# ACT instead of DVE applies the norms ahead of the scan and the gates

**Profiler page.** The page is one execution under the profiler, slowest core; times in us unless marked ns, Lnnn a source line. Parts: engine busy times, 40 slices in busy tenths (PEclk is TensorE's granted clock), DMA queues, the critical chain, the costliest instruction groups (busy, mean ns, idle before and its releaser), DMA issues.

```text
span 798.8 us, 7242 instructions
## 1 busy us (share of the span) xinstructions
PE 626.3 (78%) x2265; PEld 346.4 (43%) x2265; DVE 531.0 (66%) x1140; ACT 198.9 (25%) x387; POOL 105.9 (13%) x119
## 2 busy tenths in 40 slices
PE   4668999879997587998887997634766699877566
PEld 2334456535563444554454554311352344432254
DVE  7665477155993738998659998599958445442355
ACT  1101212226341153331263230532101132221100
POOL 3010202300001000001000010000000345551200
PEclk9999999999998699999999999558877999987889
DMA  9901000209001056000091010598170289997397
GB/s 324 351 13 47 21 6 27 100 22 369 32 0 60 0 212 224 1 34 26 2 346 56 1 40 20 212 335 239 50 217 33 66 262 335 325 287 216 96 403 307
DMA packets 46537, 114.21 MB, mean 143 GB/s; under 512 B 5220, under 2 KB 31973, under 8 KB 45989
## 3 DMA queue, kind: packets, MB, share of 16 engines
q1 hardware_dynamic: 38740, 94.74, 35.0%
q0 software_dynamic: 5456, 16.91, 6.5%
q10 hardware_dynamic: 2304, 2.10, 0.8%
HBM read 84.11 MB, written 29.62 MB: 142 GB/s over the span
## 4 chain that ended last, share of the span: by engine, by line
PE 41%; DVE 36%; DMA 8%; issue 6%; ACT 5%; SPq 3%; POOL 0%; DVEq 0%; POOLq 0%; ACTq 0%
DVE scan_area L1186 8%; PE gate_ps L660 6%; PE up_ps L660 5%; DVE scan_area L1182 4%; DVE scan_area L1189 4%; PE misc_ps L632 4%; PE gate_ps L788 4%; DMA front_area<-in_wd 4%; DMA bc<-part_rows 3%; PE misc_ps L677 3%; PE turn_ps L611 3%; DVE work L1258 3%; PE misc_ps L759 3%; DVE keep L1256 3%; DVE sig L1126 2%
## 5 line engine op out<-in xcount | busy, mean ns | idle before, releaser
L660 PE MATMUL gate_ps<-big,front_area 128*128 x160 | 88.9, 684 | 2.7 <-ACT front_area L841 1.7
L660 PE MATMUL up_ps<-big,front_area 128*128 x160 | 79.3, 620 | 0.0
L1186 DVE TENSOR_TENSOR_SCAN scan_area<-scan_area 128x1024 f32<-128x1024 f32 x32 | 73.3, 2292 | 3.3
L677 PE MATMUL misc_ps<-big,front_area 128*128 x320 | 72.7, 380 | 2.8 <-issue 1.8
L1126 DVE SCALAR_TENSOR_TENSOR sig<-sig,gate_ps 128x512 f32<-128x512 f32 (+1 forms) x52 | 35.6, 684 | 58.0 <-ACT sig L877 57.8
L710 PE MATMUL ssm_ps<-scan_area,ident 128*128 128x512 f32 x128 | 62.8, 626 | 12.7 <-DVE scan_area L1189 12.7
L677 PEld LDWEIGHTS misc_ps<-big,front_area 128*128 128x128 f32 x320 | 60.5, 190 | 19.1 <-issue 11.9
L877 ACT ACTIVATE sig<-gate_ps 128x512 f32<-128x512 f32 (+1 forms) x52 | 30.9, 594 | 134.4 <-PE up_ps L660 85.4
L660 PEld LDWEIGHTS up_ps<-big,front_area 128*128 128x128 f32 x160 | 33.2, 207 | 44.1 <-issue 44.1
L941 ACT ACTIVATE scan_area<-scan_area,a_col 128x511 f32<-128x511 f32 x64 | 42.1, 714 | 38.8 <-DVE scan_area L1186 36.9
L611 PE MATMUL turn_ps<-ident,front_area 128*128 128x128 f32 x208 | 33.2, 290 | 21.3 <-DVE front_area L1037 10.2
(11 more groups left out here) (201 smaller groups left out, 931.0 us busy)
## 6 DMA issues: line engine op xcount, KB each, us to landing
bc<-bc_dram SPq DMA_DIRECT2D x4, 4096.0 KB, 13.4
part_rows<-zeros SPq DMA_DIRECT2D x16, 768.0 KB, 16.5
big<-in_wgu SPq DMA_DIRECT2D x15, 704.0 KB
front_area<-in_wgu SPq DMA_DIRECT2D x9, 704.0 KB
big<-part_rows SPq DMA_DIRECT2D x8, 768.0 KB, 10.0
big<-in_wd SPq DMA_DIRECT2D x15, 352.0 KB
scan_area<-in_wgu SPq DMA_DIRECT2D x6, 704.0 KB
front_area<-part_rows SPq DMA_DIRECT2D x5, 768.0 KB, 22.0
```

The lines of the kernel that those rows point to most:

```text
L660: mm = pe.matmul(bank[:], xs_t[:, k, j, :], gu0[:, expert_of[b, j], k, g, half * 512:(half + 1) * 512], start=(k == 0), stop=(k == K - 1))
L677: mm = pe.matmul(misc_ps[:, 0:D], h0_t[:, half, c * P:(c + 1) * P], dn0[:, expert_of[b, j], half * 4 + c, :], start=(half == 0 and c == 0) ...
L1186: nc.vector.tensor_tensor_scan(buf.rearrange(flat), d_a[:, g % 2, :, :].rearrange(flat), buf.rearrange(flat), 0.0, ALU.mult, ALU.add).then ...
```

**Starting point.**

| what | value |
|---|---|
| time, median of 3 runs | 805.14 us (803.31 to 812.79) |
| profiled execution | 800.5 us, span 798.8 us |
| PE busy | 626.3 us, 78% |
| DVE busy | 531.0 us, 66% |
| ACT busy | 198.9 us, 25% |
| POOL busy | 105.9 us, 13% |
| chain that ended last | PE 41%, DVE 36%, DMA 8%, issue 6%, ACT 5% |

**Reference program.**

```python
def _layernorm(x, axis=-1, eps=1e-05):
    m = jnp.mean(x, axis=axis, keepdims=True)
    v = jnp.var(x, axis=axis, keepdims=True)
    return (x - m) / jnp.sqrt(v + eps)

x = x + attention(_layernorm(x))          # layer 0
x = x + two_experts(_layernorm(x))
x = x + scan(_layernorm(x))               # layer 1: delta, exp, associative scan over 512 steps
x = x + experts_64_top6(_layernorm(x))    # gates by softmax, and a shared expert
...
```

**Modification.** For the norms of the scan and of the gates, DVE stops after the inverse root r and writes one more column, minus mean times r. ACT applies `x * r + column` to the four tiles, in its share of `ssm_in` and `gates_in`, ahead of its copies of the turned tiles. PE waits for ACT's four operations. The waits that guard the buffers move with the writer. The norms of the attention and of the first experts are not touched.

```diff
 LN = 3 * J + 3 + 3 * NEWTON
+LN_PAIR = LN - J + 1
...
             def ssm_in(b, _):
                 pe.wait_ge(w_ssm_loaded, 16 * 5)
-                pe.wait_ge(ln_steps[2], (b + 1) * LN)
+                pe.wait_ge(ln_applied[2], (b + 1) * J)
                 turn_tiles(xn_s, J)
...
             def gates_in(b, _):
                 pe.wait_ge(w_tail_loaded, 16 * 5)
-                pe.wait_ge(ln_steps[3], (b + 1) * LN)
+                pe.wait_ge(ln_applied[3], (b + 1) * J)
                 turn_tiles(xf, J)
...
+            def apply_norm(n, b, dst):
+                act.wait_ge(ln_steps[n], (b + 1) * LN_PAIR)
+                for j in range(J):
+                    nc.scalar.activation(dst[:, j, 0:D], x_res[:, b * J + j, :], ACT.Identity,
+                                         bias=ln_w[n][:, 1, j:j + 1], scale=ln_w[n][:, 2, j:j + 1]
+                                         ).then_inc(ln_applied[n], 1)
+
             def ssm_in(b, _):
...
+                wait_from_one(act, group_summed, b * GROUPS)
+                apply_norm(2, b, xn_s)
                 move_tiles(back_t, J)
...
             def gates_in(b, _):
+                wait_from_one(act, table_stored, b * 16)
+                apply_norm(3, b, xf)
                 move_tiles(gate_t, J)
...
-            def norm(n, b, dst):
+            def norm(n, b, dst=None):
...
+                if dst is None:
+                    wait_from_one(dve, ln_applied[n], b * J)
...
+                if dst is None:
+                    stt(out=t, in0=mv[:, :, 0], scalar=-1.0, in1=r, op0=ALU.mult, op1=ALU.mult).then_inc(s, 1)
+                    return
                 for j in range(J):
                     ts(dst[:, j, 0:D], x_res[:, b * J + j, :], mv[:, j, 0:1], r[:, j:j + 1],
                        ALU.subtract, ALU.mult).then_inc(s, 1)
...
             def ssm_norm(b, _):
-                wait_from_one(dve, group_summed, b * GROUPS)
-                norm(2, b, xn_s)
+                norm(2, b)
...
             def gates_in(b, _):
-                wait_apart(dve, passed["dve"], (table_stored, b * 16))
-                norm(3, b, xf)
+                norm(3, b)
```

More of the change, by code:

```diff
@@ L299, in build @@
         ln_steps = [sem(f"ln_steps{i}") for i in range(4)]
+        ln_applied = {i: sem(f"ln_applied{i}") for i in (2, 3)}
         attn_steps = sem("attn_steps")
@@ L1009, in wide @@
                 return ap.unsqueeze(2).broadcast_to([P, ap.shape[1], n])
-            def norm(n, b, dst):
+            def norm(n, b, dst=None):
                 s, w, mv = ln_steps[n], ln_w[n], ln_mv[n]
+                steps = LN if dst is not None else LN_PAIR
+                if dst is None:
+                    wait_from_one(dve, ln_applied[n], b * J)
                 for j in range(J):
                     nc.vector.bn_stats(ln_st[n][:, j, :], x_res[:, b * J + j, :]).then_inc(s, 1)
-                wait_apart(dve, passed["dve"], (s, b * LN + J))
+                wait_apart(dve, passed["dve"], (s, b * steps + J))
@@ L1017, in norm @@
                 for j in range(J):
                     nc.vector.bn_aggr(mv[:, j, :], ln_st[n][:, j, :]).then_inc(s, 1)
-                dve.wait_ge(s, b * LN + 2 * J)
+                dve.wait_ge(s, b * steps + 2 * J)
                 ts(w[:, 0, :], mv[:, :, 1], EPS, None, ALU.add).then_inc(s, 1)
-                dve.wait_ge(s, b * LN + 2 * J + 1)
+                dve.wait_ge(s, b * steps + 2 * J + 1)
                 v, t, r = (w[:, row, :] for row in range(3))
                 ts(t.bitcast(I32), v.bitcast(I32), 1, None, ALU.logical_shift_right).then_inc(s, 1)
-                dve.wait_ge(s, b * LN + 2 * J + 2)
+                dve.wait_ge(s, b * steps + 2 * J + 2)
@@ L1027, in norm @@
                 ts(r.bitcast(I32), t.bitcast(I32), -1.0, float(HALF_EXPONENT), ALU.mult, ALU.add).then_inc(s, 1)
                 for step in range(NEWTON):
-                    dve.wait_ge(s, b * LN + 2 * J + 3 + 3 * step)
+                    dve.wait_ge(s, b * steps + 2 * J + 3 + 3 * step)
                     tt(t, r, r, ALU.mult).then_inc(s, 1)
-                    dve.wait_ge(s, b * LN + 2 * J + 4 + 3 * step)
+                    dve.wait_ge(s, b * steps + 2 * J + 4 + 3 * step)
                     stt(out=t, in0=t, scalar=-0.5, in1=v, op0=ALU.mult, op1=ALU.mult).then_inc(s, 1)
-                    dve.wait_ge(s, b * LN + 2 * J + 5 + 3 * step)
+                    dve.wait_ge(s, b * steps + 2 * J + 5 + 3 * step)
@@ L1034, in norm @@
                     stt(out=r, in0=t, scalar=1.5, in1=r, op0=ALU.add, op1=ALU.mult).then_inc(s, 1)
-                dve.wait_ge(s, b * LN + 2 * J + 3 + 3 * NEWTON)
+                dve.wait_ge(s, b * steps + 2 * J + 3 + 3 * NEWTON)
+                if dst is None:
+                    stt(out=t, in0=mv[:, :, 0], scalar=-1.0, in1=r, op0=ALU.mult, op1=ALU.mult).then_inc(s, 1)
+                    return
                 for j in range(J):
```

**Forecast.** Bound in turn by scan chains on DVE and, between them, a program-order chain through PE, ACT and DVE. Delays less the 1 us credit gave 10.7; with some 2 slack, about +8.5 on 805.14: 813.5 us, range 804 to 820.

**Effect.** The changed kernel takes 823.34 us, median of 4 runs (818.2 to 827.91), against 806.02 us before (803.31 to 812.79): ratio 1.02, 95% interval 1.0111 to 1.0289. It is slower; whether by more than 2%, the interval leaves open. The profiled execution took 822.1 us, its span 820.4 us against 798.8.

The account below looks back on a forecast made before the run.

Parts of the forecast that it names:

- ACT's squares in the third gates: Third batch's gates: ACT must apply the norm, let PE turn and copy before it reaches the scan's squares; +3.5 us.
- the second gates would pay: Second batch's gates: the application waits for bias operations ending at 401.93, moving PE's next product to about 405.7; +2.5 us.
- one norm would hide: Of the eight norms moved to ACT, one was expected to add no delay.
- DVE's relief: About 13 us removed from DVE, mostly where it waits afterwards; credited with only 1 us.
- the price of a set of four on ACT: Four applications on ACT estimated at about 1.6 us, from a 398 ns copy of 128x288.
- The three norms forecast at 0.4 us each: Three other norms pay about 0.4 us each for the column operation and the hand-over; 1.2 us in the sum.
- The second scan input, forecast +2: Second scan input: delay like the first's, where PE's turns begin later; +2 us.
- The first scan input, forecast +2.5: First scan input: PE's turns, begun at 172.18 before the tanh ended, now begin near 174.8; +2.5 us.
- The term for slack: Over the whole kernel, some 2 us of the summed 10.7 us were expected to be taken up by slack.

**Why the prediction was wrong.**

The forecast was a slower kernel, 813.5 us in a range of 804 to 820, with a 0.12 chance of more than 2%. The measured 823.34 us lies above the range. The direction held, and the waits arose where the forecast put them; their price was too low, and PE's clock, which made the dearest place dearer, was no term of the sum.

**The main cause.** ACT runs its program in order, and at four places the new application stood behind other work of ACT and ahead of work that PE or ACT's own next operations waited for. With the same operations on ACT, as long as before, but three of them moved to earlier points of ACT's program, the kernel took 810.19 us, against 823.34 us for the change as made and 804.88 us for the kernel without it in the same round of runs. Between the first scans of the first and of the fourth batch, 9.3 of the 13.6 us that the change added were gone. What the three places themselves added (second scan input, second and third gates) fell from 4.8, 3.7 and 4.0 us to -0.5, 1.5 and 0.5.

**What held.** That ACT's squares in the third gates would be pushed back by application, turns and copies, forecast +3.5 us: the squares began 17.04 us later than before, 13.06 of it carried in from earlier (the projection's first bias operation began at 520.12 for 507.06), so +4.0. That the second gates would pay, forecast 2.5: they paid 3.7 up to PE's next product. That one norm would hide: the third scan input's cost 0.3. That DVE's relief would be worth little, credited with 1 us: DVE was busy 9.4 us less, but the scans went no faster. From the first to the last scan of a batch it took 43.36 us before and 43.39 after in the first batch, and 48.61 and 48.64 in the fourth.

**Step that failed: the price of a set of four on ACT, taken as 1.6 us.** It came from a copy of 398 ns, which takes no scale and no bias from columns. The application takes 585 ns, and a set of four took 2.07 us against 1.38 on DVE. The trace before had an activation with a bias column, 128x512, at 0.69 us beside a plain copy of the same size at 0.58; that row was the nearer one. The three norms forecast at 0.4 us each (first gates, fourth scan input, fourth gates) delayed ACT's copies by 0.94 to 0.97. The Trainium skill, ScalarE: Activation LUTs, section What ACT_TABLE_LOAD costs, states 186 ns + 0.833 ns per element, about 93 ns more for each pointer operand, and an overlap of about 93 ns between neighbours; for 256 columns with both operands that is 585 ns, by estimate, and 493 ns for each further one. The trace agrees: 583 to 600 ns alone, and a set of four in 2.06 to 2.08 us.

**Step that was missing: PE's clock behind the new idle time.** The sum counted waits alone. At the second scan input, forecast +2, PE waited 2.74 us with nothing to do, the granted clock of that stretch went from 1.00 to 0.56 of full speed, that is to about its lower level, 1.2 for 2.4 GHz, and the products behind it went from 1.92 to 3.65 us and, twice, from 1.12 to 2.07: 3.6 us on top of the wait. The first scan input, forecast +2.5, lost 1.7 us in the same product beside its wait of 2.80; but with the scan's norms alone on ACT the same wait there was followed by that product at 1.92 us, so this loss is not shown to come from the wait. With useless products put into PE's waiting time at the first two scan inputs and the second gates, and ACT's program as in the change, the products of the second scan input were back at 1.92 and 1.12 us, the clock at 1.00, and 4.8 of the 13.6 us came back. That kernel took 810.98 us; its ratio to the kernel before, 1.0165 (1.0041 to 1.029), is too wide to price the clock by the whole time. The Trainium skill, TensorE: Matmul & The Clock Gate, Part 1, says that the throttled clock is the default and that activity releases it; by that rule the waits cost more than their length, and the trace agrees at the second scan input, though not every run does at the first. Part of it overlaps with the main cause: without the late application there is no idle time to lower the clock.

**The term for slack, some 2 us: about the size, not the reason.** Of the 3.45 us by which the first batch's first scan was late, 2.7 were gone ahead of the first gates. But no idle time took them up: two PE products there, which the change did not touch, took 3.78 and 3.10 us before and 1.98 and 1.88 after. With the three applications moved earlier the first of them took 3.78 us again. The sum had no term for this, and what decided it is not shown, so it was luck, and it hid part of the loss.

**What stays open.** Of the 21.6 us between the two profiled spans, 3.5 lie ahead of the first scan and 4.6 behind the fourth batch's first. Kernels in which nothing was changed there differed from the one before by 2.6 and 5.0 us in those parts, so single profiles don't say how much of it the change made. Of each kernel one execution is read. Moving the applications earlier and filling PE's waits were not tried together.

**What to carry to other kernels.**

Before work moves to an engine with low busy time, find the point in that engine's program where it will stand: what it waits behind there, and what waits behind it. Take its price from a row with the same operands, scale and bias columns included. A wait put on PE can cost more than its length, so look at the granted clock of what follows it. If the operands are ready sooner, an earlier place in the program can take back most of the loss: here 9.3 of 13.6 us, with 1.5 us still lost where the work then stood ahead of another operation.

**What was not expected of the hardware.**

At the second scan input an idle time of 2.74 us on PE was followed by products at about half their speed (3.65 for 1.92 us), and products whose result nobody reads, put into that idle time, kept the speed. At the first scan input the same product took 3.65, 2.92 and 1.92 us in three kernels behind the same wait of 2.80 us. An activation with scale and bias from columns took 585 ns for 128x256, more than a plain copy of 128x512 from a PSUM bank (569 ns in the page before). The profile put most of PE's waits for these applications under "issue" (28.6 us in 8 waits of the turns between 150 and 650 us, 11.9 us in 3 before), and the chain's line for ACT fell from 5% to 4% while ACT was the engine waited for.
